# Cross-attention: the last group is divided with its queries on partitions, and half of the last projection is moved between two steps' values

## The edit

The first half of the output projection for query block 0 now follows the values of step 126, and that for block 1 the values of step 127. Two transposes turn all of `o_raw` for the last group, so that queries are on partitions. VectorE takes the reciprocals of the 8 denominators of each partition (one for each of 4 heads in 2 query blocks) and multiplies 128x128 values with them, one instruction each. Two matmuls with the identity as the moving operand turn the quotients back, ScalarE copies block 0 and VectorE copies block 1 into `attn`, and the second half of the projection runs. Three matmuls that nothing reads stand ahead of the wait for the quotients, two ahead of the last projections.

```diff
@@ -273,7 +273,13 @@
         ln0 = bcast_rows[:, NL:2 * NL, :]
 
 
-        last_values = ring[P - GH * DH:P, RING - 1, 0:HQ]
+        last_turned = [ps[P - GH * DH:P, qb, 0:P] for qb in range(QB)]
+        last_inverse = stats[:].rearrange("p q n -> p (q n)")[:, 0:QB * GH]
+        last_rows = full[:, 0, 0:QB * GH * DH]
+
+        def last_attn(qb):
+            return attn[P - GH * DH:P, NC - 1, P * qb:P * qb + P]
+
 
 
         raw_ctx = probs[:, 0:KH, :].rearrange("p k (c n) -> p k c n", c=NC)
@@ -338,7 +344,8 @@
         attn_ready = sem("attn_ready")
         last_moved = sem("last_moved")
         last_inverted = sem("last_inverted")
-        last_ready = sem("last_ready")
+        last_scaled = sem("last_scaled")
+        last_ready = [sem(f"last_ready{qb}") for qb in range(QB)]
         abs_summed = sem("abs_summed")
         thr_ready = sem("thr_ready")
         tern_link = sem("tern_link")
@@ -656,7 +663,7 @@
 
                 pe.wait_ge(attn_ready, QB * (NC * u + c) + qb + 1)
                 if (u, c) == (UNITS - 1, NC - 1):
-                    pe.wait_ge(last_ready, qb + 1)
+                    pe.wait_ge(last_ready[qb], 1)
                 return nc.tensor.matmul(dst[:, 0:D], attn[:, c, P * qb:P * qb + P], wo[:, u // 2, c, :],
                                         start=(c == 0), stop=(c == NC - 1))
 
@@ -757,8 +764,9 @@
                 elif kind == "dens":
 
                     pe.wait_ge(o_copied, GROUPS)
-                    mm = nc.tensor.matmul(dst[P - GH * DH:P, 0:HQ], eye[:, 1:P:2], o_raw[:, (GROUPS - 1) % 2, :],
-                                          start=True, stop=True)
+                    for qb in range(QB):
+                        qs = slice(P * qb, P * qb + P)
+                        mm = nc.tensor.transpose(dst[:, qs], o_raw[:, (GROUPS - 1) % 2, qs], eye)
                 elif kind == "o":
                     for c in range(NC):
                         mm = project_out(dst, item, c)
@@ -836,15 +844,25 @@
 
             outs = [item for item in PLAN[STEPS] if item[0] == "o"]
             banks = [start_item(item) for item in outs]
-            for bank, item in zip(banks, outs):
+            def project_first(qb):
                 for c in range(NC - 1):
-                    project_out(bank, item, c)
-            for s in range(STEPS - TAIL_VALUES, STEPS):
+                    project_out(banks[qb], outs[qb], c)
+
+            for qb, s in enumerate(range(STEPS - TAIL_VALUES, STEPS)):
                 values(s)
+                project_first(qb)
             fill(("dens",))
 
-            nc.tensor.matmul(last_values, eye[:, 0:P:2], o_raw[:, (GROUPS - 1) % 2, :], start=True, stop=True
-                             ).then_inc(last_moved, 1)
+            def keep_busy(n):
+                for _ in range(n):
+                    nc.tensor.matmul(ps[:, SCORE_BANKS - 1, 0:P], ones[:], ones[:], start=True, stop=True)
+
+            keep_busy(3)
+            pe.wait_ge(last_scaled, 1)
+            for qb in range(QB):
+                nc.tensor.matmul(last_turned[qb], last_rows[:, P // 2 * qb:P // 2 * qb + P // 2], eye,
+                                 start=True, stop=True).then_inc(last_moved, 1)
+            keep_busy(2)
             for bank, item in zip(banks, outs):
                 project_out(bank, item, NC - 1).then_inc(ring_full, 1)
 
@@ -999,6 +1017,8 @@
                     elif item[0] in SCALAR_KINDS:
                         empty(item)
             copy_o(GROUPS - 1)
+            act.wait_ge(last_moved, 1)
+            nc.scalar.copy(last_attn(0), last_turned[0]).then_inc(last_ready[0], 1)
 
 
         @block.vector
@@ -1080,15 +1100,16 @@
 
             def divide_last():
 
-                rows, c = slice(P - GH * DH, P), NC - 1
+                raw = bank_of(("dens",))[:, 0:HQ]
                 dve.wait_ge(ring_full, NUMBER["dens",] + 1)
-                for qb in range(QB):
-                    qs = slice(P * qb, P * qb + P)
-                    nc.vector.reciprocal(dens[rows, c, qs], bank_of(("dens",))[rows, qs]).then_inc(last_inverted, 1)
-                    dve.wait_ge(last_moved, 1)
-                    dve.wait_ge(last_inverted, qb + 1)
-                    nc.vector.tensor_tensor(attn[rows, c, qs], last_values[:, qs], dens[rows, c, qs], ALU.mult
-                                            ).then_inc(last_ready, 1)
+                nc.vector.reciprocal(last_inverse, raw[:, 1::HROWS]).then_inc(last_inverted, 1)
+                dve.wait_ge(last_inverted, 1)
+                nc.vector.tensor_tensor(last_rows.rearrange("p (n d) -> p n d", d=DH),
+                                        raw[:, 0::2].rearrange("p (n d) -> p n d", d=DH),
+                                        last_inverse.unsqueeze(2).to_broadcast([P, QB * GH, DH]), ALU.mult
+                                        ).then_inc(last_scaled, 1)
+                dve.wait_ge(last_moved, 2)
+                nc.vector.tensor_copy(last_attn(1), last_turned[1]).then_inc(last_ready[1], 1)
 
             def low_part(item):
 
```

## The computation

```python
# layer 0: exact projections, layer norm after the residual
Q, K, V = heads(x @ Wq.T + bq), heads(ctx @ Wk.T + bk), heads(ctx @ Wv.T + bv)
a = softmax(Q @ K^T / 4) @ V
x = layernorm(a @ Wo.T + bo + x) * gamma + beta
# layer 1: layer norm before q, weights rounded to -1, 0, 1 times mean |W|
q = layernorm(x) * gamma' + beta' ; q, k, v = bitlinear(q), bitlinear(ctx), bitlinear(ctx)
a = softmax(q @ k^T / 4) @ v
out = x + (a @ bit_quant(Wo).T + bo)
```

## Where the time went without the edit

| what | value |
|---|---|
| time, median of 3 runs | 253.88 us (253.65 to 254.83) |
| the profiled execution's own time | 254.78 us |
| its span, slowest core (core 6) | 253.2 us |
| spans of the 8 cores | 249.4 to 253.2 us |
| TensorE busy, matmul | 237.7 us (94%) |
| VectorE busy | 195.0 us (77%) |
| ScalarE busy | 179.8 us (71%) |
| GpSimd busy | 87.8 us (35%) |
| last add of the residual ends | 251.14 us in the span |
| TensorE busy from 245.8 to 251.5 us | 2.39 of 5.7 us |

### One profiled run, no edit

One profiled execution on the slowest core, in us unless ns is written; L12 is line 12 of the kernel. 1 busy time (PEld: TensorE's weight loads), 2 busy tenths in 40 slices (PEclk: granted clock), 3 DMA queues, 4 the chain that ended last, 5 costly groups with the idle time before them and its releaser, 6 DMA issues.

```text
span 253.2 us, 7539 instructions; the slowest of 8 cores (249.4 to 253.2 us)
## 1 busy us (share of the span) xinstructions
PE 237.7 (94%) x2122; PEld 143.2 (57%) x2122; DVE 195.0 (77%) x376; ACT 179.8 (71%) x363; POOL 87.8 (35%) x99
## 2 busy tenths in 40 slices
PE   7789999999899999999999999998999999999982
PEld 7656676775475555555566565555555455654541
DVE  5449789787559998987888999887899999892005
ACT  2244368896487886789788887678788788788850
POOL 1199599559941685150301001160403001000110
PEclk9999999999799999999999999999999999999998
DMA  5818839013734542000401000000211001100201
GB/s 116 264 35 175 208 125 217 15 32 106 211 76 87 126 114 57 5 11 5 139 7 21 26 4 21 4 18 5 89 53 31 5 15 23 55 3 16 36 10 41
DMA packets 11658, 16.51 MB, mean 65 GB/s; under 512 B 3124, under 2 KB 8564, under 8 KB 11620
## 3 DMA queue, kind: packets, MB, share of 16 engines
q1 hardware_dynamic: 10648, 14.44, 23.5%
q0 software_dynamic: 528, 1.25, 1.6%
q10 hardware_dynamic: 444, 0.34, 0.7%
HBM read 4.79 MB, written 0.52 MB: 21 GB/s over the span
## 4 chain that ended last, share of the span: by engine, by line
PE 69%; DMA 7%; issue 6%; DVE 6%; POOL 5%; SPq 4%; ACT 2%; ACTq 0%; DVEq 0%; POOLq 0%
PE po L812 22%; PE ps L789 17%; PE ring L684 16%; PE ring L650 4%; DMA cols<-col_consts 4%; PE ps L642 3%; PE ring L660 3%; DVE negmax L1049 2%; DMA q_stack<-strip 2%; SPq L485 2%; PE ring L692 2%; SPq L483 1%; DMA dens<-o_raw 1%; PE ring L642 1%; POOL y L1319 1%
## 5 line engine op out<-in xcount | busy, mean ns | idle before, releaser
L1049 DVE TENSOR_REDUCE negmax<-ring 128x1 f32<-128x512 f32 x256 | 160.7, 683 | 18.2 <-PE ring L684 17.3
L974 ACT ACTIVATE probs<-ps 128x512 f32<-128x512 f32 x256 | 137.5, 598 | 31.6 <-PE ps L789 29.1
L789 PE MATMUL ps<-q_stack,k_stack 64*128 64x256 f32 x512 | 88.0, 312 | 2.6 <-DMA q_stack<-strip 1.4
L684 PE MATMUL ring<-k_stack,q_stack 64*128 64x512 f32 x256 | 85.4, 452 | 0.9 <-issue 0.2
L789 PEld LDWEIGHTS ps<-q_stack,k_stack 64*128 64x128 f32 x512 | 61.0, 186 | 32.9 <-issue 30.5
L812 PE MATMUL po<-probs,vx 128*32 128x256 f32 x768 | 57.6, 391 | 0.3 <-ACT o_raw L946 0.2
L684 PEld LDWEIGHTS ring<-k_stack,q_stack 64*128 64x128 f32 x256 | 39.6, 185 | 23.9 <-issue 21.4
L1251 POOL TENSOR_TENSOR attn<-attn,dens 128x128 f32<-128x128 f32 (+1 forms) x16 | 7.1, 458 | 101.7 <-DMA dens<-strip 80.8
L812 PEld LDWEIGHTS po<-probs,vx 128*32 128x32 f32 x768 | 17.5, 108 | 17.4 <-issue 8.6
L812 PE MATMUL po<-probs,k_split 128*32 128x256 f32 x256 | 19.6, 389 | 0.2
L660 PE MATMUL ring<-wo,attn 128*128 128x256 f32 x32 | 9.1, 404 | 2.4 <-DVE attn L1090 1.8
(11 more groups left out here) (128 smaller groups left out, 218.4 us busy)
## 6 DMA issues: line engine op xcount, KB each, us to landing
k_stack<-k_split SPq DMA_DIRECT2D x12, 256.0 KB, 4.5
k_stack<-k_split_next SPq DMA_DIRECT2D x9, 256.0 KB, 4.3
q_stack<-q_split SPq DMA_DIRECT2D x9, 128.0 KB, 2.1
probs<-ctxT SPq DMA_DIRECT2D x2, 512.0 KB, 7.9
attn<-o_raw SPq DMA_DIRECT2D x15, 64.0 KB, 2.0
q_stack<-q_split POOLq DMA_DIRECT2D x6, 128.0 KB, 2.1
dens<-strip SPq DMA_DIRECT2D x5, 128.0 KB
y<-w_rest SPq DMA_DIRECT2D x2, 256.0 KB, 6.9
```

The costliest lines, as they stand in the source:

```text
L684: mm = nc.tensor.matmul(dst, q_stack[lane, 2 * g + j, at:at + P], k_stack[l][lane, 2 * g + j, BANK * kh:BANK * kh + BANK], start=True, sto ...
L789: mm = nc.tensor.matmul(ps[:, n % SCORE_BANKS, HQ * j:HQ * j + HQ], k_stack[l][lane, 2 * g + j, P * kb:P * kb + P], q_stack[lane, 2 * g + ...
L974: nc.scalar.activation(probs[:, s % PROBS, BANK * i:BANK * i + BANK], ps[:, n % SCORE_BANKS, :], ACT.Exp, scale=SCALE).then_inc(probs_read ...
L1049: nc.vector.tensor_reduce(negmax[:, G % 2, qb, i, j, kh:kh + 1], src, AX.X, ALU.max, negate=True).then_inc(vector_emptied, 1)
```

## Forecast, written ahead of the run

The prediction took a chain of single instructions, each waiting for the one before, to set the last 10 us, with no engine the limit. Its terms, -0.55 - 0.7 + 0.4 = -0.85 us, gave 253.0 us, range 252.1 to 254.1 us.

## On the chip

The edit hardly moved the run time (-0.41%).

| | before | after the change |
|---|---|---|
| median of 20 runs | 255.21 us | 254.76 us |
| lowest run | 253.65 us | 252.69 us |
| ratio after / before, 95% interval | | 0.9959 (0.9939 to 0.9979) |
| profiled execution, span of its slowest core | 253.2 us | 252.4 us |

The ratio leaves out the few runs in which a whole die ran at a lower clock, the medians do not. The change makes the kernel 0.41% faster, which is 1.05 us of 255.2 us (0.5 to 1.6 us by the interval). Twenty runs put the kernel before at 255.21 us, and not at the 253.88 us of the first three.

The account below looks back on a forecast made before the run.

Parts of the forecast that it names:

- the division: First reciprocal to last projection: one short reciprocal replaces two long rounds, 2.1 us instead of 2.8, a gain of 0.7 us.
- the moved half: Before the last values: block 1's half of 1.10 us of projection records moves behind them, about 0.55 us off the chain.
- The chain of single instructions: In the last 10 us no engine is the limit; single instructions, each waiting for the one before, set the end.
- the transposes: Opening the division stretch, they cost about what the denominator matmul did, so no gain was counted.
- the loss at the end: Both last projections and both adds run back to back, about 0.4 us lost behind the first projection's start.
- the five idle matmuls: Three ahead of the wait (1.15 us) and two behind it (0.75 us) lengthen the division stretch; 0.35 us added.
- The rival: Idle matmuls at half clock or blocking projections a microsecond more; copies and adds queue, tail gains nothing: 254.3 us.

## Looking back

### Why the predicted time was wrong while the gain came out near

**The main cause of the measured outcome.** The kernel became 1.05 us (0.41%) faster, mainly because its last group is now divided after one reciprocal of 8 elements a partition, 0.21 us, instead of two rounds with a reciprocal of 128 elements, 0.96 us, each. With the new division alone the stretch from the last scores to the last add took 7.79 us against 8.64 us before and 7.55 us with the whole change, so the division carries 0.85 of 1.09 us; 0.08 of that is lost clock in the one traced execution of the kernel before. That it is the length of the reciprocals was shown without turning anything: with both cut to 8 elements in the old layout, the way from the copy of the last result to the last add fell from 5.29 to 3.98 us. The rest, 0.24 us, is the moved half projection: with this alone the copy of the last result started 3.02 us after the last scores instead of 3.28 us.

**The gain: 0.85 us predicted, 1.05 us measured (1.09 us in the traced stretches), in part by luck.** The chain of single instructions was the right mechanism, but single terms were off by more than the sum was: 0.31 us too much for the moved half, 0.22 us too little for the division, 0.21 us for the transposes, 0.04 us for the loss at the end, and 0.08 us of lost clock that had no term. In part these cancel.

**The step that failed: the level, and with it the range.** The prediction took 253.88 us, the median of three runs, as the level, and 0.85 us off gave 253.0 us with a range of 252.1 to 254.1 us. The measured median was 254.76 us. The change is not what lies between: the same unchanged kernel came to 255.21 us over 20 runs, 1.3 us above its first three. As a ratio the forecast was 253.03 / 253.88 = 0.9967, inside the measured 0.9939 to 0.9979. The prediction did write that the run-to-run spread is about as large as the gain, but drew the range as if the level were known: its upper end of 254.1 us lies below the highest of the three runs that it had, 254.83 us. The spread could be read ahead of the runs: the time is that of the slowest of 8 cores, and in one execution of the kernel before these lay between 249.4 and 253.2 us. Spans and clocks of three cores in the execution after:

```profile
core 0: 252.4 us, clock 0.993
core 1: 249.5 us, clock 1.000
core 2: 251.5 us, clock 0.986
```

Core 0 lost its clock far from the end. Its stretches (us, PE busy, PEclk, DMA share, GB/s):

```profile
60.00:65.00 5.00, 3.75 (x40) 1.00 0.33 99
65.00:70.00 5.00, 4.93 (x35) 0.67 0.88 260
```

Behind a stretch with TensorE busy 75%, the granted clock averaged 0.67 for 5 us, that is about 3.3 us at 1.2 GHz. Over the 17 runs of the kernel after that the ratio uses, 88 core spans at a mean clock of 0.999 or more average 250.1 us, 36 at 0.992 or 0.993 average 251.4 us, and 12 at 0.987 or less 252.7 us; in 15 of the 17 the slowest core was one below full clock, and in the other two such a core tied with one at full clock. So the dips are a large part of what sets the time of a run, which went from 252.69 to 256.01 us in these 17. They are not all of it: the spans at full clock alone go from 247.8 to 252.1 us. A median of three runs did not fix the level to 1 us. What makes a core dip in one run and not in the next was not tried.

**The moved half projection: direction right, 0.55 us predicted, 0.24 us measured.** The prediction halved the 1.10 us of four records. Two things shrink it. From its start to that of the values behind it, this projection takes 1.03 us with four records and 0.63 us with two, so taking two away saves 0.4 us and not half of 1.10. And values, projection, values has one change of shape more than projection, values: with the whole projection put between the two values, so that the same work stood ahead of the copy, it came 0.17 us later. What is left, 0.4 - 0.17 = 0.23 us, is the 0.24 us measured. The Trainium skill, TensorEngine Tiling (Array Packing), Key Properties, says that "Mode switching requires drain": going from tiles of one size in the array to another lets TensorE run empty. The run agrees, the values being 128x32 tiles and the projection 128x128, and the order with the extra change took 0.17 us more. Whether the draining or the loading of the wider weights takes that time was not separated.

**The division: a gain of 0.7 us predicted from the first reciprocal to the last projection, 0.92 us measured.** This stretch took 1.86 us and not 2.1, since the prediction let the five idle matmuls, which nothing reads, add 0.35 us. With them left out the projection started only 0.20 us earlier. The three ahead of the wait had ended at 247.33 us, when VectorE was still multiplying; the prediction had charged each of their six records 0.19 us, while all six took 0.83 us. The rest of that sum, 1.7 us for reciprocal, multiply, turning back, copy and handovers, was 1.66 us.

**The transposes: no gain predicted, 0.21 us measured.** The prediction let the two transposes that open the stretch cost what the matmul that fetched the denominators did. Two transposes took 0.41 us, the matmul of two records 0.62 us, and the first reciprocal started 1.03 us after the copy instead of 1.24 us.

**The loss at the end: 0.4 us predicted, 0.36 us measured.** The prediction counted that both projections and both adds would run back to back. They do, and the last add ends 1.63 us after the first of these projections starts, against 1.27 us after the last one before.

**The rival, slower by idle matmuls at half clock that block the projections: it did not come.** The two ahead of the last projections cost 0.13 us at full clock. Nor did the idle matmuls protect the clock of that projection in a way that shows: in the one traced execution without them all 8 cores kept it through the last projection. The kernel before had two cores of 8 where the last projection took 0.77 and 1.19 us instead of 0.67.

### What to carry to other kernels

Where a division sits on a serial tail, count the elements on each partition: laying them out so that each partition inverts 8 denominators and not 256 paid 0.77 us here, even after turning there and back on TensorE. Moving independent work into a wait was worth its marginal records less the change of tile shape that it added (0.4 - 0.17 us), not half of its whole length (0.55 us). On a kernel whose time is that of the slowest of 8 cores, forecast the ratio and take the width of the level from the spread between the cores, before trusting three runs to half a microsecond.

### What the runs showed of the hardware

A reciprocal out of PSUM took 0.96 us for 128 elements a partition and 0.21 us for 8, so (0.957 - 0.208) / 120 = 6.2 ns an element. The 8 elements took the same on 64 partitions as on 128. A whole multiply of 128 elements took 0.29 us, at most 2.3 ns an element. The Trainium skill, VectorE: DVE Perf Modes, in First, the fixed hardware budget, tells of a reciprocal that is divided iteratively with a repeat count of 8; the trace agrees as far as it goes, as each further element of a reciprocal cost over twice what one of a multiply can have cost.

Lost clock lengthened the last projection (over 0.7 us instead of 0.67 us) on 2, 0, 1 and 4 of 8 cores in the four kernels that kept the two long reciprocals, and the granted clock stayed at full through it on all 32 cores of the four kernels with short ones, with idle matmuls or without. In the kernel before the clock fell on two more cores right behind that projection, where it cost nothing. One execution of each is behind this, so that the shorter tail keeps the clock is a hint, and not shown.
